# Attention loop: scores issued one pair ahead, and the softmax denominator broadcast before its reciprocal

**Profiler page.** One profiled execution on the slowest core, in us unless ns is written; L12 is line 12 of the kernel. 1 busy time (PEld: TensorE's weight loads), 2 busy tenths in 40 slices (PEclk: granted clock), 3 DMA queues, 4 the chain that ended last, 5 costly groups with the idle time before them and its releaser, 6 DMA issues.

```text
span 5534.7 us, 42928 instructions; the slowest of 8 cores (5513.0 to 5534.7 us)
## 1 busy us (share of the span) xinstructions
PE 3181.7 (57%) x13297; PEld 1252.9 (23%) x13297; DVE 1111.2 (20%) x2130; ACT 1070.4 (19%) x1463; POOL 43.7 (1%) x65
## 2 busy tenths in 40 slices
PE   0453333347234344344334334399999999999980
PEld 0221111123000000000000002144444444444430
DVE  4103333300322222222222212210101101010112
ACT  3221100022122222222222221111111111112110
POOL 0000000000000000000000000000000000000000
PEclk9975666668555555555555557699999999999995
DMA  4220000031000000000000011303113032130304
GB/s 153 57 45 9 12 12 16 12 50 23 0 0 0 0 0 0 0 0 0 0 0 0 0 31 46 62 1 61 28 34 61 1 61 36 26 61 1 61 20 162
DMA packets 56030, 158.58 MB, mean 29 GB/s; under 512 B 4224, under 2 KB 5248, under 8 KB 55808
## 3 DMA queue, kind: packets, MB, share of 16 engines
q0 software_dynamic: 39248, 95.54, 9.7%
q1 hardware_dynamic: 16560, 60.30, 3.1%
HBM read 209.42 MB, written 33.55 MB: 44 GB/s over the span
## 4 chain that ended last, share of the span: by engine, by line
PE 57%; DVE 15%; ACT 10%; issue 8%; DMA 7%; DVEq 1%; ACTq 1%; SPq 0%; POOLq 0%; PEldq 0%
PE pA L157 27%; PE pB L157 21%; PE pw L157 7%; ACT p2pb L841 6%; DVE p2rlf L876 4%; DMA p4s<-s_sp 2%; PE pt L162 1%; DMA p0x<-x 1%; DVE p2pb L856 1%; DVE p2pb L854 1%; PE ps L157 1%; DVE p1o1f L549 1%; DVE p2tmp L788 1%; DMA s_sp<-p1sout 1%; DVEq L73 1%
## 5 line engine op out<-in xcount | busy, mean ns | idle before, releaser
L157 PE MATMUL pB<-p3w,p3hid 128*128 128x512 bf16 x4096 | 889.2, 379 | 37.3 <-ACTq L96 36.1
L157 PE MATMUL pA<-h3T,p3w 128*128 128x512 bf16 x4096 | 891.5, 380 | 0.1
L157 PE MATMUL pw<-p2pb,p2vaug 128*65 128x512 bf16 x640 | 330.9, 620 | 716.5 <-DVEq L96 410.3
L1067 ACT ACTIVATE p3hid<-pA 128x512 bf16<-128x512 f32 x512 | 305.8, 597 | 1473.9 <-PE pA L157 1473.9
L157 PEld LDWEIGHTS pB<-p3w,p3hid 128*128 128x128 bf16 x4096 | 398.4, 98 | 528.0 <-issue 52.1
L1089 DVE SCALAR_TENSOR_TENSOR acc<-pB,p3comb,acc 128x512 f32<-128x512 f32 x256 | 192.1, 751 | 1618.0 <-PE pB L157 1618.0
L157 PEld LDWEIGHTS pA<-h3T,p3w 128*128 128x128 bf16 x4096 | 401.2, 98 | 484.9 <-issue 3.3
L157 PEld LDWEIGHTS pw<-p2pb,p2vaug 128*65 128x65 bf16 x640 | 60.2, 143 | 997.1 <-issue 997.1
L841 ACT ACTIVATE p2pb<-pB,p2nmub 128x1024 bf16<-128x1024 f32 x160 | 178.3, 1115 | 478.2 <-PE pB L157 478.2
L876 DVE RECIPROCAL p2rlf<-pw 1x512 f32<-1x512 f32 x64 | 214.7, 3355 | 99.5 <-PE pw L157 99.5
L841 ACT ACTIVATE p2pb<-pA,p2nmub 128x1024 bf16<-128x1024 f32 x160 | 178.3, 1115 | 260.8 <-PE pA L157 259.0
(11 more groups left out here) (157 smaller groups left out, 1946.6 us busy)
## 6 DMA issues: line engine op xcount, KB each, us to landing
p3w<-w POOLq DMA_DIRECT2D x16, 4096.0 KB, 26.5
p0x<-x SPq DMA_DIRECT2D x16, 512.0 KB, 4.2
xn_sp<-p0xn SPq DMA_DIRECT2D x16, 512.0 KB, 2.9
h_sp<-p0h1b POOLq DMA_DIRECT2D x16, 512.0 KB, 2.9
s_sp<-p1sout SPq DMA_DIRECT2D x16, 512.0 KB, 2.6
p2xnr<-xn_sp SPq DMA_DIRECT2D x16, 512.0 KB, 3.2
p4x<-x SPq DMA_DIRECT2D x16, 512.0 KB, 4.9
p4s<-s_sp SPq DMA_DIRECT2D x16, 512.0 KB, 5.7
```

Of the source, the lines that this page charges most:

```text
L157: t.matmul(o, l, r, start=st, stop=sp), sig=sig)
L1067: e.activation(hv[:, m, :], pb[:, 0:512], AF.Silu), sig=True)
```

**Timings so far.**

| what | value |
|---|---|
| time, median of 2 runs | 5535.47 us (5535.34 to 5535.6) |
| the profiled execution | 5536.3 us, span of the slowest core 5534.7 us |
| busy over the span | PE 3181.7 us (57%), DVE 1111.2 (20%), ACT 1070.4 (19%) |
| attention loop, 1586 to 3266 us | 1680 us |
| exp of a pair (L841, 128x1024) | 1115 ns, 320 of them |
| reciprocal (L876, 1x512) | 3355 ns, 64 of them |
| granted TensorE clock, 1586 to 3266 us | 0.50 (PE busy 676 us) |
| granted TensorE clock, 1245 to 1270 us (projections) | 1.00 (PE busy 25.00 us of 25) |

**Reference program.**

```python
scores = jnp.einsum('bqhd,bkhd->bhqk', q, k) / jnp.sqrt(jnp.asarray(hd, h.dtype))
causal = jnp.tril(jnp.ones((S, S), bool))
scores = jnp.where(causal, scores, jnp.asarray(-1000000000.0, h.dtype))
a = jax.nn.softmax(scores, axis=-1)
out = jnp.einsum('bhqk,bkhd->bqhd', a, v).reshape(B, S, D)
```

**Change tried.** The body of the pair loop is split in two functions: `emit_sc` (scores, exp, masks) and `emit_pv` (the two PV matmuls). The scores of pair p+1 are issued ahead of the PV of pair p. At the end of a block ScalarE copies the denominator row to bf16, the matmul broadcasts it, and VectorE takes the reciprocal of the broadcast 64x512 tile straight from PSUM into f32, and multiplies. `rlf` is no longer used; `lb` becomes f32.

```diff
--- before.py
+++ after.py
@@ -812,10 +812,11 @@
     pbuf = [sb(f"p2pb{i}", [128, 1024], BF16, stack=pesQ) for i in range(2)]
     rlb = sb("p2rlb", [128, 512], BF16, stack=pesQ)
     rlf = sb("p2rlf", [128, 512], F32, stack=pesQ)
-    lb = sb("p2lb", [128, 512], BF16, stack=pesQ)
+    lb = sb("p2lb", [128, 512], F32, stack=pesQ)
     scmark = [None, None]
     expmark = [None, None]
-    pvfree = None
+    pvgate = [None, None]
+    pvfree = [None]
     bcfree = None
     for h in range(c.p2_heads):
         m0 = h // 2
@@ -823,7 +824,8 @@
         for I in range(4):
             qblk = qv[pr:pr + 64, m0, I * 512:(I + 1) * 512]
             npairs = 2 * (I + 1)
-            for p_ in range(npairs):
+
+            def emit_sc(p_):
                 par = p_ % 2
                 PS = c.pA if par == 0 else c.pB
                 if scmark[par] is not None:
@@ -842,8 +844,7 @@
                                       bias=nmub[:, h // 2:h // 2 + 1]), sig=True)
                 sch.certify("scalar")
                 scmark[par] = sch.mark("scalar")
-                dmin = 2 * p_ - 4 * I
-                if dmin >= -1:
+                if 2 * p_ - 4 * I >= -1:
                     sch.wait("vector", scmark[par])
                     for r in range(2):
                         d_ = 2 * p_ + r - 4 * I
@@ -858,12 +859,15 @@
                                      pbuf[par][:, r * 512 + 128 * d_:r * 512 + 128 * (d_ + 1)],
                                      c.triu[:, :], OP.mult), sig=True)
                     sch.certify("vector")
-                    gate = sch.mark("vector")
+                    pvgate[par] = sch.mark("vector")
                 else:
-                    gate = scmark[par]
-                sch.wait("tensor", gate)
-                if p_ == 0 and pvfree is not None:
-                    sch.wait("tensor", pvfree)
+                    pvgate[par] = scmark[par]
+
+            def emit_pv(p_):
+                par = p_ % 2
+                sch.wait("tensor", pvgate[par])
+                if p_ == 0 and pvfree[0] is not None:
+                    sch.wait("tensor", pvfree[0])
                 for r in range(2):
                     j = 2 * p_ + r
                     mmi(c, c.pw[0:65, 0:512], vv[:, j, h, 0:65],
@@ -871,30 +875,33 @@
                         (p_ == 0 and r == 0), (p_ == npairs - 1 and r == 1),
                         sig=True)
                 expmark[par] = sch.mark("tensor")
+
+            emit_sc(0)
+            for p_ in range(npairs):
+                if p_ + 1 < npairs:
+                    emit_sc(p_ + 1)
+                emit_pv(p_)
             m_pv = sch.mark("tensor")
-            sch.wait("vector", m_pv)
-            sch.emits("vector", lambda e: e.reciprocal(rlf[64:65, 0:512],
-                                                       c.pw[64:65, 0:512]))
-            sch.emit("vector", lambda e: e.tensor_copy(rlb[64:65, 0:512],
-                                                       rlf[64:65, 0:512]), sig=True)
-            sch.certify("vector")
-            sch.wait("tensor", sch.mark("vector"))
+            sch.wait("scalar", m_pv)
+            sch.emit("scalar", lambda e: e.copy(rlb[64:65, 0:512], c.pw[64:65, 0:512]),
+                     sig=True)
+            sch.certify("scalar")
+            sch.wait("tensor", sch.mark("scalar"))
             if bcfree is not None:
                 sch.wait("tensor", bcfree)
             mmi(c, c.ps[4][0:64, 0:512], c.onesb[64:65, 0:64], rlb[64:65, 0:512],
                 True, True, sig=True)
-            sch.wait("scalar", sch.mark("tensor"))
-            sch.emit("scalar", lambda e: e.copy(lb[0:64, 0:512], c.ps[4][0:64, 0:512]),
-                     sig=True)
-            sch.certify("scalar")
-            bcfree = sch.mark("scalar")
-            sch.wait("vector", bcfree)
+            sch.wait("vector", sch.mark("tensor"))
+            sch.emits("vector", lambda e: e.reciprocal(lb[0:64, 0:512],
+                                                       c.ps[4][0:64, 0:512]))
+            sch.certify("vector")
+            bcfree = sch.mark("vector")
             dsto = omv[pr:pr + 64, m0, I * 512:(I + 1) * 512]
             sch.emit("vector", lambda e, d=dsto:
-                     e.tensor_tensor(d, c.pw[0:65, 0:512][0:64, 0:512] if False else c.pw[0:64, 0:512],
-                                     lb[0:64, 0:512], OP.mult), sig=True)
+                     e.tensor_tensor(d, c.pw[0:64, 0:512], lb[0:64, 0:512], OP.mult),
+                     sig=True)
             sch.certify("vector")
-            pvfree = sch.mark("vector")
+            pvfree[0] = sch.mark("vector")
 
     if c.p2_stage < 7:
         pesQ.close()
```

**Forecast.** The prediction took a serial chain, with no engine full, to bound the attention loop; 5535 us less about 610 (38 x 16 heads) and 70 for the clock gave 4860 us, 8 times in 10 between 4770 and 4940.

**Effect.** The edit saved 10.8% of the run time.

The kernel after takes 4944.4 us (median of 11 runs) against 5536.9 us (median of 10). A program on 8 cores has a second, slower state of the clock in some executions; the ratio leaves those runs out: 0.8921, 95% interval 0.8878 to 0.8963; 0.8921 x 5536.9 is 4939 us, some 597 us less (by the medians 592). The forecast was 4860 us with a range of 4770 to 4940: direction and main mechanism right, the gain forecast some 80 us too large. By the ratio the time lies 1 us inside the upper end of the range; the median of all runs lies 4 us outside.

What follows compares the result with a forecast made beforehand.

Steps and rivals of the forecast that it cites:

- The main cause: Attention loop: with the next scores issued ahead of PV, exp runs behind TensorE's four matmuls, removing TensorE's 1.55 us idle a pair.
- The pitch of a pair off the diagonal: Attention loop, 12 such pairs a head: each was to take about 1.95 us instead of 3.55.
- the pair before it overlaps: Block's masked pairs: the last still waits 4.5 us from its scores to its PV, but the preceding pair overlaps.
- The reciprocal stays on the chain, about 6.5 us instead of 8.0: Block end, last PV to next block's PV: about 6.5 us after, 8.0 before, with the next two scores and exps underneath.
- 3.35 us should stand for 64 partitions: Block end: the reciprocal's time goes by the columns, so over 64 partitions it still takes 3.35 us.
- The rival that would have eaten all of the gain: Block end: reciprocal over 64 partitions costs some 13 us, eating all 610 us over 64 blocks; 5535 us or more.
- The sum for the blocks: Attention loop: 11.1 + 3.84 I us for query blocks I = 1 to 3, 10.8 for I = 0; 67 us a head against 105.
- denser matmuls should also lift the clock ... I estimate 70 us for it: Longer blocks of the attention loop: clock rises from half level in part, pairs there bounded by exp at about 1.35 us; 70 us.

**Why the prediction was right about the gain and wrong about its size.**

- **The main cause, forecast and shown.** The gain is the overlap of the next pair's scores and exp with the current pair's PV. With this reordering alone and the old block end the attention loop (first to last block-end multiply) went from 1670.2 to 1156.9 us, 513.3 of the 586.8 us of the whole change. In the old order TensorE waited 1.55 us in each pair off the diagonal for an exp; with the reordering alone its waits for an exp fell from 306.2 to 40.6 us, and PV's waits for VectorE, which makes the masks, from 410.3 to 169.4. In the whole change no wait for an exp is left. The pitch of a pair off the diagonal was forecast as 1.95 us and measured as 1.92 to 1.96, against 3.55 before. About 217 of the 513 us come with the two masked pairs of each block, which the forecast had only as "the pair before it overlaps" and yet sized well.
- **"The reciprocal stays on the chain, about 6.5 us instead of 8.0" was nearly right.** Measured 6.66 us; but the 8.0 us were one of the longer cases, the medians are 7.77 before and 6.65 after, so it is worth 1.1 us a block and not 1.5. It works in another way than a count of the chain's pieces suggests: with the scores ahead but the old block end the same stretch took 7.78 us and the wait ended with the next block's exp, as it did in the kernel before. TensorE's next scores stand behind the broadcast, and the old broadcast waited 4.55 us for the reciprocal. The new one waits 1.12 us for a copy, so scores and exps slip under the reciprocal. The new block end alone brought 70.5 us, and on top of the scores ahead 1156.9 - 1083.4 = 73.5.
- **"3.35 us should stand for 64 partitions" was right.** The reciprocal of 64x512 took 3.35 us, that of 1x512 had taken 3.35. The rival that would have eaten all of the gain rested on this alone.
- **The sum for the blocks was 20 us too good.** Forecast 67.1 us a head. Measured: 1083.4 us for 63 blocks, with the remaining one about 1095, or 68.4 a head. The miss is spread over the blocks: broadcast to broadcast took 10.99 us (median of the heads) for the block with 2 pairs (forecast 10.8), 15.15 for 4 (14.9), 19.06 for 6 (18.8) and 22.97 for 8 (22.6). A part of it is a slip: the forecast says 1.95 us a pair, but its sum takes 3.84 us for two.
- **The step that failed: "denser matmuls should also lift the clock ... I estimate 70 us for it".** It was worth nothing. The granted clock stayed 0.50 in every stretch of the loop, also where TensorE was busy for 11.76 us without a gap. Behind the 70 us stands only that denser matmuls lift the clock; the one stretch at the full level that was shown beforehand is that of the projections, 1.00 at 25.00 us busy of 25. The forecast did not ask with what TensorE would be busy: the projections' matmuls have 128 rows of weights, the scores 64. With the scores over 128 rows and nothing else changed but the values of the attention weights, the granted clock in the loop was 0.61 and the kernel took 4881 us; with PV at 128 columns instead of 65 it stayed 0.50 and 4935 us; with both, 0.63 and 4868 us. The idle stretches at the block ends were there in all of these runs, so they are not what kept it down. Nor is it likely that the small gaps between 64-row and 128-row matmuls did: in a stretch ahead of the loop the clock was 1.00 after seven 128-row matmuls in 3.40 us, 2.85 us of them busy, which is no denser than the loop.
- These 70 us and the 20 us of the blocks are 90; the forecast's own sum, 5535 - 610 - 70 = 4855 us, was rounded up to 4860. That accounts for the miss, 4939 (by the ratio) against 4860, within some 6 us. That the time lies in the range at all, by 1 us, is owed to its upper end, which left 10 us over a sum in which the clock is worth nothing; it says nothing for the forecast of the clock.
- **Open.** How much of the gain with the scores over 128 rows is the clock's, and whether the rows alone brought it, since the attention weights had other values too. That loop was 61 us shorter (1083.4 to 1022.2). At half clock a pair took 1.71 us instead of 1.95; over the 192 pairs off the diagonal that gives at most 46 us (an estimate, as if none had run at the higher clock; the blocks without such pairs took 10.99 us in both), so some 15 us or more are the clock's.

On the clock, the Trainium skill ("TensorE: Matmul & The Clock Gate", the part on the HAM clock gate) says that a monitor sets it by how busy the array has recently been. This trace agrees in the projections, where the clock went from 0.50 to 1.00 in a stretch without idle time (between 311 and 317 us). It does not agree in the attention loop if busy is read as the profile's busy share: there it stayed 0.50 at a share of 1. Filling the other 64 rows in the scores made the difference, be it by the rows or by the values that came with them.

**What to carry to other kernels.**

Where one engine runs A, another B on its result, and the first then C, issue the next A ahead of the current C: here this reordering alone took 31% off the loop (1670.2 to 1156.9 us) with no instruction less. At a boundary look at what stands behind a waiting instruction in program order: a slow operation (3.35 us) moved from ahead of the broadcast to behind it costs the same on its own chain, but lets the next block's scores start (1.1 us a block, 70 us in all). Before a higher clock is put into a sum, find a stretch with the same matmul shapes at that clock, not only one with the same busy share.

**What the hardware showed that was not expected.**

- With 64-row scores alternating with 128-row PV, two matmuls of 512 columns take 0.96 us at half clock; with 128 rows in both, 0.86 us, and the number of columns (65 or 128) makes no such difference (0.96 with PV at 128 columns). So about 0.1 us is lost in each change between 64 and 128 rows. It is the change and not the 64 rows: the four score matmuls behind a broadcast, all of 64 rows, start 0.40 to 0.43 us apart, and from a 64-row matmul to a 128-row one or back it is 0.56 us. The Trainium skill ("TensorE: Matmul & The Clock Gate", part on packing small matmuls) says that a weight load overlaps with running matmuls only when the row groups differ. The runs do not bear that out: with equal row groups, 64 or 128 rows, the loads hide, and time is lost where the rows change. The measurement decides.
- The granted clock was 0.50 over the whole attention loop with TensorE without idle time for up to 11.76 us (2587.52 to 2599.28), and rose in parts of the blocks once the scores had 128 rows (0.61 over the loop).
- VectorE's reciprocal takes 3349 ns for 64x512 from PSUM and 3355 ns for 1x512, so the time goes by the columns and not by the partitions; that of 128x8 took 203 ns. The three together give about 6.3 ns a column and some 150 ns besides (an estimate). The multiply of 64x512 took 683 ns.
